# A causal attention layer with rotated positions, recast as one stream of two-head steps over four batches

## What was changed

`rope_layer` no longer loops over batches. A new class `Stream` walks 128 steps (4 batches, 4 groups of four heads, 2 pairs of heads, 4 query tiles); a step treats the two heads of a pair. Queries and keys of a pair lie in rows 0-63 and 64-127 of `qT` and `kT`, and the two score matmuls of a step contract 64 rows each and write two banks. Projections, turning of the input and multiplication by `wo` are jobs that share two PSUM banks with the turned probabilities, and are put between the steps; a group's queries and keys are projected and rotated while the group before is attended. Joining the rotated halves takes 16 operations of 32 rows for each group, where it took 8 of 32 and 4 of 64. The bias of the values is added when the output is copied, and the 1-row matmuls for it go. The negation of the maximum and the reciprocal act on two heads at once. Both normalisations' statistics for all batches are taken at the start.

```diff
+class Stream:
...
+    HEADS, TURN_LAG, VALUES_LAG = 2, 2, 3
+
+    def __init__(self, s, nk, steps, first, tail, keys, jobs, probs=6, turned=4, biased=4):
+        self.nk, self.steps, self.first, self.end = nk, steps, first, steps + tail
+        self.keys, self.jobs = keys, jobs
+        self.deep, self.width = nk // 512, min(nk, 512)
+        self.pairs = 2 // self.deep
+        self.scores = [s.ps(f"scores{i}", [P, nk]) for i in range(2 * self.pairs)]
+        self.ring = [s.ps(f"ring{i}", [P, 512]) for i in range(2)]
+        self.out = [s.ps(f"out_ps{c}", [P, S]) for c in range(2)]
...
+    def tensor(self, nc, pe, core, q, k, v, ready, values_ready, job):
+
+        def score(n):
+            ready(n)
+            if n >= self.pairs:
+                pe.wait_ge(self.maxed, 2 * (n - self.pairs + 1))
+            for h in range(self.blocks(n)):
+                k0, k1 = h * 512, min((h + 1) * 512, self.keys(n))
+                for j in range(2):
+                    last = nc.tensor.matmul(self.scores[n % self.pairs * 2 + j][:, k0:k1], q(n, j), k(n, j)[:, k0:k1],
+                                            start=True, stop=True)
+                    if h == self.blocks(n) - 1:
+                        last.then_inc(self.scored, 1)
+
+        def turn(n, j):
+            u = 2 * n + j
+            if j == 0:
+                pe.wait_ge(self.divided, n + 1)
+            for h in range(self.blocks(n)):
+                t = self.open(pe, ("turned", u, h))
+                k1 = min((h + 1) * 512, self.keys(n))
+                for at in range(h * 512, k1, P):
+                    last = nc.tensor.transpose(t[:, at - h * 512:at - h * 512 + P], self.probs[u % len(self.probs)][:, at:at + P], core.ident[:])
+                last.then_inc(self.filled, 1)
+
+        def values(n, part):
+            NT = self.keys(n) // P
+            if part == 0:
+                values_ready(n)
+                pe.wait_ge(self.kept, self.count(("turned", 2 * n + 1, self.blocks(n) - 1)))
+                if n >= 2 * QT and n % QT == 0:
+                    pe.wait_ge(self.out_kept, n // QT - 1)
+            for t in range(NT // 2) if part == 0 else range(NT // 2, NT):
+                for j in range(2):
+                    last = nc.tensor.matmul(self.out[n // QT % 2][64 * j:64 * j + 64, n % QT * P:(n % QT + 1) * P], v(n, j, t),
+                                            self.probsT[(2 * n + j) % len(self.probsT)][:, t * P:(t + 1) * P],
+                                            start=(t == 0), stop=(t == NT - 1))
+            if part == 1:
+                last.then_inc(self.valued, 1)
+
+        for n in range(self.first, self.end):
+            if self.alive(n):
+                score(n)
+            for j in range(2):
+                if self.alive(n - self.TURN_LAG):
+                    turn(n - self.TURN_LAG, j)
+                if self.alive(n - self.VALUES_LAG):
+                    values(n - self.VALUES_LAG, j)
+            for key in self.jobs(n):
+                job(key, self.open(pe, key)).then_inc(self.filled, 1)
...
+        for n in range(self.first, self.end):
+            for j in range(2):
+                if self.alive(n - self.TURN_LAG):
+                    copy(n - self.TURN_LAG, j)
+                if self.alive(n):
+                    exp(n, j)
+            done = n - self.VALUES_LAG - 1
+            if self.alive(done) and done % QT == QT - 1:
+                act.wait_ge(self.valued, done + 1)
+                keep(done // QT, self.out[done // QT % 2]).then_inc(self.out_kept, 1)
+            for key in self.jobs(n):
+                if self.uses[self.use[key]][0] == "kept":
+                    act.wait_ge(self.filled, self.use[key] + 1)
+                    job(key, self.bank(key)).then_inc(self.kept, 1)
+            extra(n)
...
+        def maximum(n):
+            for j in range(2):
+                u = 2 * n + j
+                dve.wait_ge(self.scored, u + 1)
+                if u >= len(self.biased):
+                    dve.wait_ge(self.exped, u - len(self.biased) + 1)
+                nc.vector.tensor_tensor_reduce(out=self.biased[u % len(self.biased)][:, 0:self.keys(n)],
+                                               in0=self.scores[n % self.pairs * 2 + j][:, 0:self.keys(n)],
+                                               in1=bias(n)[:, 0:self.keys(n)], scale=1.0, scalar=NEG, op0=ALU.add, op1=ALU.max,
+                                               accum_out=self.top[:, u % 8:u % 8 + 1])
+            dve.drain()
+            at = slice(2 * n % 8, 2 * n % 8 + 2)
+            nc.vector.tensor_scalar(self.neg[:, at], self.top[:, at], -1.0, None, ALU.mult).then_inc(self.maxed, 2)
+
+        def divide(n):
+            at = slice(2 * n % 8, 2 * n % 8 + 2)
+            dve.wait_ge(self.exped, 2 * n + 2)
+            nc.vector.reciprocal(self.inv[:, at], self.sums[:, at])
+            dve.drain()
+            for j in range(2):
+                row = self.probs[(2 * n + j) % len(self.probs)][:, 0:self.keys(n)]
+                last = nc.vector.tensor_scalar(row, row, self.inv[:, (2 * n + j) % 8:(2 * n + j) % 8 + 1], None, ALU.mult)
+            last.then_inc(self.divided, 1)
+
+        for n in range(self.first, self.end):
+            if self.alive(n):
+                maximum(n)
+            if self.alive(n - 1):
+                divide(n - 1)
+            extra(n)
...
+    SPAN, OS = 8, 10
+    groups = B * G
+    steps = groups * SPAN
+
+    def jobs(n):
+
+        k, at = n // SPAN + 1, n % SPAN
+        todo = []
+        if 0 <= k < groups:
+            if at == 2:
+                todo += [("k", k, 0), ("k", k, 1)]
+            if at in (3, 4):
+                todo += [("v", k, at - 3)]
+            if k % G == G - 1 and at in (5, 6) and k + 1 < groups:
+                todo += [("x", (k + 1) // G, at - 5)]
+        if n == -11:
+            todo += [("x", 0, 0), ("x", 0, 1)]
+        if at == 7 and (k + 1) < groups:
+            todo += [("q", k + 1, 0), ("q", k + 1, 1)]
+        if n >= SPAN * G and n % (SPAN * G) in range(4, 8) and n // (SPAN * G) <= B:
+            todo += [("proj", n // (SPAN * G) - 1, n % (SPAN * G) - 4)]
+        return todo
...
+        st = Stream(s, S, steps, -11, 8, lambda n: (n % QT + 1) * P, jobs)
...
+        qT, kT = [[s.sb(f"{n}{i}", [P, 2, S]) for i in range(2)] for n in ("q", "k")]
+        v = [s.sb(f"v{i}", [P, QT, 2 * P]) for i in range(2)]
...
+            def job(key, t):
+                kind, k, e = key
+                b, g = k // G, k % G
+                if kind == "x":
+                    pe.wait_ge(xn_ready, k + 1)
+                    for q in range(QT):
+                        last = nc.tensor.transpose(t[:, q * P:(q + 1) * P], xn[k % 2][:, q, e * P:(e + 1) * P], core.ident[:])
+                elif kind in ("q", "k"):
+                    if g == 0 and e == 0 and kind == "q":
+                        pe.wait_ge(st.kept, st.count(("x", b, 1)))
+                    for c in range(DC):
+                        m = 2 * g + e
+                        last = nc.tensor.matmul(t[:], wqk[:, 0 if kind == "q" else 1, c, m * P:(m + 1) * P], xnT[:, c, :],
+                                                start=(c == 0), stop=(c == DC - 1))
+                elif kind == "v":
+                    for h in range(2):
+                        at = slice((2 * e + h) * P, (2 * e + h + 1) * P)
+                        for c in range(DC):
+                            last = nc.tensor.matmul(t[:, h * 2 * P:(h + 1) * 2 * P], xnT[:, c, at], wv[:, c, g * 2 * P:(g + 1) * 2 * P],
+                                                    start=(c == 0), stop=(c == DC - 1))
+                else:
+                    if e == 0:
+                        pe.wait_ge(st.out_kept, KO * (k + 1))
+                    for c in range(KO):
+                        nc.tensor.matmul(t[:, 0:D], outT[(KO * k + c) % OS][:, e * P:(e + 1) * P], wo[:, c, :], start=(c == 0), stop=False)
+                    last = nc.tensor.matmul(t[:, 0:D], ones[:], bo[:], start=False, stop=True)
+                return last
...
-            with pe.Fori(0, B) as b:
...
+            st.tensor(nc, pe, core,
+                      lambda n, j: qT[n // SPAN % 2][64 * j:64 * j + 64, n // QT % 2, n % QT * P:(n % QT + 1) * P],
+                      lambda n, j: kT[n // SPAN % 2][64 * j:64 * j + 64, n // QT % 2, :],
+                      lambda n, j, t: v[n // SPAN % 2][:, t, n // QT % 2 * P + 64 * j:n // QT % 2 * P + 64 * j + 64],
+                      ready, values_ready, job)
...
+            def normalize(b):
+                t = xn[b % 2]
+                if b >= 2:
+                    dve.wait_ge(st.filled, st.use["x", b - 2, 1] + 1)
+                for q in range(QT):
+                    at = slice(b * QT + q, b * QT + q + 1)
+                    nc.vector.tensor_scalar(t[:, q, :], core.x[:, b * QT + q, :], mv[:, at, 0], rstd[:, at], ALU.subtract, ALU.mult)
+                dve.drain()
```

(146 more changed lines are left out.)

86 lines of the change are left out of this document (56 added, 30 removed).

## What the kernel has to compute

```python
xn = _rmsnorm(x, gamma1)          # x has been layer-normalised before
q = (xn @ q_w + q_b)              # 256 -> 1024, 16 heads of 64; k and v alike
q = _rope(q, theta)               # even and odd columns x1, x2:
k = _rope(k, theta)               #   [x1*cos - x2*sin, x1*sin + x2*cos]
scores = jnp.einsum('bhqd,bhkd->bhqk', q, k) * scale
scores = jnp.where(causal, scores, -jnp.inf)
attn = jax.nn.softmax(scores, axis=-1)
ctx = jnp.einsum('bhqk,bhkd->bhqd', attn, v)
attn_out = ctx @ o_w + o_b + xn
```

## Where the time went without the edit

| | |
|---|---|
| median of three runs | 5082.52 us |
| profiled execution, its own time | 5088.75 us |
| its span | 5086.6 us |
| mean granted TensorE clock | 0.883 |
| PE busy in the span | 3809.8 us (75%) |
| DVE busy in the span | 2728.0 us (54%) |
| ACT busy in the span | 2143.9 us (42%) |
| POOL busy in the span | 652.9 us (13%) |
| first transfer of this layer issued | 971.54 us from the span's start |
| last addition into `attn` begins | 1825.0 us from the span's start |

### One profiled run, no edit

One profiled execution on the slowest core, in us unless ns is written; L12 is line 12 of the kernel. 1 busy time (PEld: TensorE's weight loads), 2 busy tenths in 40 slices (PEclk: granted clock), 3 DMA queues, 4 the chain that ended last, 5 costly groups with the idle time before them and its releaser, 6 DMA issues. The chain is left out here.

```text
span 5086.6 us, 63184 instructions
## 1 busy us (share of the span) xinstructions
PE 3809.8 (75%) x21454; PEld 2084.7 (41%) x21454; DVE 2728.0 (54%) x6603; ACT 2143.9 (42%) x3749; POOL 652.9 (13%) x431
## 2 busy tenths in 40 slices
PE   6986999687877855660887878658837877876887
PEld 2433343244434443550455455458733221212444
DVE  4652777576565743223555555420026978885554
ACT  3552444343534411110545454312215766774554
POOL 0001000000000004223000000021123543441000
PEclk8997999799999967995999999869978988986887
DMA  3000000000000003772000000037733433441000
GB/s 124 1 7 31 1 1 1 35 1 1 1 1 1 1 6 105 211 212 83 5 1 5 6 1 1 1 126 273 280 131 115 156 115 126 138 147 49 1 0 16
DMA packets 149872, 320.49 MB, mean 63 GB/s; under 512 B 18376, under 2 KB 73977, under 8 KB 144570
## 3 DMA queue, kind: packets, MB, share of 16 engines
q1 hardware_dynamic: 125034, 172.61, 10.3%
q0 software_dynamic: 24528, 143.91, 8.5%
HBM read 277.66 MB, written 38.80 MB: 62 GB/s over the span
## 5 line engine op out<-in xcount | busy, mean ns | idle before, releaser
L1980 PE MATMUL l3x_rb<-l3x_tents,l3x_kv 128*32 128x512 f32 x2560 | 356.1, 659 | 185.0 <-ACT l3x_tents L2072 183.4
L2072 ACT ACTIVATE l3x_tents<-l3x_tents 128x2048 f32<-128x2048 f32 x240 | 454.9, 1916 | 4.6 <-DVE l3x_tents L2146 4.6
L2146 DVE TENSOR_SCALAR l3x_tents<-l3x_ixb,l3x_loc 128x2048 f32<-128x2048 f32 x320 | 428.7, 1386 | 28.2 <-DMA l3x_under<-spots 28.1
L1890 POOL TENSOR_SCALAR l3x_under<-l3x_under,l3x_bounds 128x512 f32<-128x512 f32 x80 | 290.6, 3634 | 360.9 <-DMA l3x_under<-spots 360.9
L308 DVE CUSTOM_DVE_ANT_0 l2x_biased<-l2x_scores,l2x_added 128x1024 f32<-128x1024 f32 x128 | 156.2, 1220 | 240.8 <-issue 233.2
L269 ACT ACTIVATE l2x_probs<-l2x_biased,l2x_neg_max 128x1024 f32<-128x1024 f32 x128 | 147.2, 1150 | 268.8 <-DVE l2x_neg_max L311 267.6
L663 ACT ACTIVATE lb_probs<-lb_tb,lb_mcol 128x512 f32<-128x512 f32 x256 | 175.0, 687 | 196.2 <-DVE lb_tb L733 107.7
L218 PE MATMUL l2x_scores<-l2x_kT,l2x_q_own 128*128 128x512 f32 x512 | 246.1, 606 | 6.9 <-ACT l2x_kT L1624 6.9
L717 DVE CUSTOM_DVE_ANT_0 lb_vb<-lb_vb,lb_added 128x512 f32<-128x512 f32 x256 | 176.1, 695 | 100.5 <-PE lb_vb L546 98.9
L1980 PEld LDWEIGHTS l3x_rb<-l3x_tents,l3x_kv 128*32 128x32 f32 x2560 | 63.6, 115 | 391.6 <-ACT l3x_tents L2072 253.4
L225 PE MATMUL l2x_probsT_ps<-core_ident,l2x_probs 128*128 128x128 f32 x1024 | 140.5, 282 | 111.2 <-ACT l2x_probsT L276 96.8
(11 more groups left out here) (566 smaller groups left out, 8363.5 us busy)
## 6 DMA issues: line engine op xcount, KB each, us to landing
l3x_ixb<-spots SPq DMA_DIRECT2D x80, 1024.0 KB, 4.9
l3x_under<-spots SPq DMA_DIRECT2D x320, 64.0 KB, 4.4
sent<-core_blank SPq DMA_DIRECT2D x1, 9984.0 KB, 31.7
l1e_xt<-sent SPq DMA_DIRECT2D x78, 128.0 KB, 4.5
made<-l1e_ys SPq DMA_DIRECT2D x78, 128.0 KB, 1.7
l2e_xt<-sent SPq DMA_DIRECT2D x39, 128.0 KB, 9.0
made<-l2e_ys SPq DMA_DIRECT2D x39, 128.0 KB, 1.7
setup_ctx<-in_ctx SPq DMA_DIRECT2D x1, 2048.0 KB, 8.5
```

Source lines behind the costliest of these rows:

```text
L1890: nc.gpsimd.tensor_scalar(under[u % IB][:], under[u % IB][:], bounds[:, 0:1], bounds[:, 1:2], ALU.max, ALU.min).then_inc(by_under, 1)
L1980: last = nc.tensor.matmul(t[32 * j:32 * (j + 1), :], kv[b % 2][:, n, HG * g + j, :], tents[u % TB][:, n, j, :], start=(n == 0), stop=False)
L2072: nc.scalar.activation(tents[u % TB][:, t].rearrange("p j q -> p (j q)"), tents[u % TB][:, t].rearrange("p j q -> p (j q)"), ACT.Relu).the ...
L2146: nc.vector.tensor_scalar(tents[u % TB][:, t].rearrange("p j q -> p (j q)"), ixb[u % IB][:].rearrange("p j q -> p (j q)"), loc[:, t:t + 1] ...
```

## On the chip

The kernel now needs 2.6% less time.

The changed kernel took 4950.37 us (median of 4 runs, 4932.59 to 4960.33), the kernel before 5079.09 us (4 runs, 5061.02 to 5093.77). The ratio is 0.9744, 95% interval 0.9702 to 0.9787: 2.6% faster, about 130 us.

The account below looks back on a forecast made before the run. With stages overlapped, the larger engine sum and uneven steps bound the layer: 170 us a batch, 680 for four, plus 20 us at each end, against 832; about 110 us saved, 100 taken, giving 4982 us, between 4935 and 5040.

Parts of the forecast that it names:

- The stages alternate, and none fills an engine: In the old layer, about 208 us a batch: projection, attention and output stages alternate, so no engine fills its time.
- Engine sums of a batch: Busy time per batch: TensorE falls from 166 to about 137 us; VectorE stays at 130, near 148 with drains and gaps.
- The 160 us that I had counted as real score time: Old score matmuls: records' 199 us include overlap, 160 counted real, so halving them saves about 20 us a batch.
- 170 us a batch: Stream: estimated time per batch with stages laid over each other, 5.3 us a step, 680 us for four batches.
- the allowance for uneven steps and waits: Stream: room above TensorE's 137 and VectorE's 148 us with drains and gaps, up to 170 us a batch.
- the 208 us that I took for each: Old layer: time taken for every batch, 832 us for the four, against which the saving was reckoned.
- The 10 us that I took off my sum for waits not seen: Whole kernel: the sum saved about 110 us; 100 was taken, to allow for unseen waits.
- The score pairs as a gain of about 20 us a batch: Score matmuls: two 64-row matmuls run at once, TensorE loses half its score time, about 20 us a batch.
- More joins on VectorE: Key rotation: 64 more joins at 0.685 us, 11 us a batch on VectorE, given back by pairing the small operations.
- The rival, ring waits and missing concurrency: Stream: pairs not concurrent, TensorE waits on rotations and ring banks; 6.9 us a step, layer 50 us more, 5130 us; slower 0.03.
- the 40 us for start and tail: Layer's ends: first group's projection and rotation, and the last output tiles, stand alone at 20 us each.

## Afterwards

### Why the prediction was right, and where a step of it failed

The main cause is that projection and rotation now run beside the attention. With everything else of the change kept, but a group's projections and rotation put in one place between the groups, the layer took 817.2 us instead of 709.2 us (before: 852.6 us) and the whole kernel 0.9974 of the time before instead of 0.9744. TensorE then waited 16 times, 137.6 us in all, for the rotated keys. That kernel stops once a group and not once a batch as the old one, and still multiplies by `wo` beside the attention, so 108 us is not an exact share. The smaller parts of the change (folded bias, joined operations, early statistics), the paired score matmuls and that multiplication have the other 35.4 us of the layer between them; the value bias matmuls alone, put back, cost 22.7 us.

- **Forecast.** I had forecast 4982 us, between 4935 and 5040; 4950 us came. The saving was put at 100 us and was 130. That it came this close is in part luck, since two terms of the sum were wrong in opposite directions, as said below.
- **The stages alternate, and none fills an engine.** This held. In the layer TensorE was busy for 659 of 854 us before; in the stream it is busy for 551 of 625 us. Of the 143 us that the layer lost, 65 are busy time of TensorE (659 to 594 over the whole layer) and the rest is idle time that went.
- **Engine sums of a batch.** I had put TensorE at about 137 us a batch, the old 166 us less 20 for the scores and 9 for the value bias. This was too low. The stream alone gives 137.7 us (550.69 / 4), but it leaves out the first group's start and the last output tiles, which the 137 us contain; with them it is (18.32 + 550.69 + 25.14) / 4 = 148.5 us. The two terms were not too large in their own rows: the scores' busy time fell from 199.1 to 108.4 us, 22.7 us a batch, and the 35.9 us of value bias went. (The 160 us that I had counted as real score time stand in no row; 199.1 us already counts records that overlap once, as 512 of 478 ns would be 244.7 us.) But other groups of the same instructions became longer, the value matmuls from 99.2 to 122.1 us and the query and key projections from 128.1 to 141.4 us; why is open. VectorE was put at 130 us busy and is about 125, 119.3 of it in the stream (477.26 / 4).
- **170 us a batch.** This term was mis-sized: 156.4 us came. The error was in the allowance for uneven steps and waits. With start and tail I had forecast 720 us, 548 of them TensorE busy and 172 not; from the first matmul to the last output tile it took 25.8 + 625.4 + 28.5 = 679.7 us, 594 of them busy and 86 not. Too little busy time and twice the idle time made up for one another in part. Four batches at 14 us each are 54 us. Against them stands that the old kernel's last batch was shorter than the 208 us that I took for each, 194.1 us, which makes the saving 14 us smaller, and that the start and the tail took 25.8 and 28.5 us where I had put 20 each. The 10 us that I took off my sum for waits not seen were not needed either.
- **The score pairs as a gain of about 20 us a batch.** I had counted the two score matmuls of a step, 64 rows each and side by side, as 20 us a batch less on the path. Here a step failed. The pairs do run at once: two matmuls over 384 keys take 0.92 us together and 1.56 us with padded queries. On the path this brings next to nothing. With the scores padded to 128 rows again, inside the stream, the layer took 713.9 us instead of 709.2, and the ratio was 0.9739 against 0.9744. With the pairs TensorE spends much of the freed time waiting for VectorE's divisions: before the turnings of the probabilities it stood idle for 36.3 us with pairs and 6.4 us without. Of TensorE's busy time in the stream the pairs save 32.7 us against padded scores, not 80 (4 * 20), and the stream became 7.1 us shorter by them. I had taken "TensorE has the larger sum" for "TensorE sets the time". Without the 20 us my sum would have been 190 us a batch, and the padded stream took 632.5 / 4 = 158.1. In the old staged order the pairs with their joins made the layer 20.8 us shorter.
- **What a page says of the pairs.** The Trainium skill, "TensorE: Matmul & The Clock Gate", section "Part 3: Packing small matmuls", says that matmuls of few rows run concurrently in distinct row groups. The trace agrees: 0.92 us for two matmuls in two row groups, against 1.56 us for two over all 128 rows. "TensorEngine Tiling (Array Packing)" of the Trainium skill, section "PSUM Bottleneck", says that such packing speeds up TensorE but not the engines that empty its banks. The trace agrees for VectorE's pass over the score banks, which was busy for 115.5 us with pairs and 118.3 us with padded scores. That this pass set the pace is not shown.
- **More joins on VectorE.** The price was right: 87.3 us for the keys where it was 43.9, at 0.682 us for each join of 32 rows. I had set it off against the paired small operations, and these did fall, from 78.7 to 41.8 us for the negations and reciprocals. In the stream the joins are not free, all the same: leaving out 65.6 us of them made the layer 46.8 us shorter. So the pairs may well cost more than they bring. With padded scores and the keys joined in 64 rows I estimate a layer of 679 us, from the 713.9 us with padded scores and the 53.3 us that 65.6 us of joins were worth there; this was not run.
- **The rival, ring waits and missing concurrency.** I had named a slower way: the pairs do not run together, TensorE waits for every rotation and every bank of the ring (the two PSUM banks that turned probabilities and projections share), a step takes 6.9 us and the kernel 5130 us. It did not come about; a step took 625.4 / 128 = 4.9 us. One part of it did: before the query and key projections TensorE stood idle for 36.3 us until ScalarE had emptied a bank of the ring, about half of its 74.7 idle us in the stream. The sum of that rival was wrong too. 128 steps of 6.9 us are 883 us, and with the 40 us for start and tail that the forecast has, they are 91 us more than 832, not 50.

What stays open is why, with the joins thinned out, the pairs still bring nothing: 584.1 us with them and 583.7 us without from first to last score matmul, though TensorE is busy for 532.5 us with them and 562.4 us without. Open too is how the 35.4 us divide.

### What to carry to other kernels

Where stages alternate between engines, look first at what each engine's sum over all stages would allow; moving the next group's preparation between the steps of the current one gave about three quarters of the layer's gain here. A matmul made twice as fast is worth only what its successor does not wait for: look at what ends the wait of the next operation on the same engine, and price what the faster form asks of other engines (here 64 more joins). To find what limits a stream, take a known amount of work off one engine and add some to the other, and compare how much of it comes through.

### What I had not expected of the hardware

The same instructions took longer beside shorter score matmuls. With pairs the 640 turnings had a mean of 303 ns, with padded scores 286 ns. The granted clock of the stream was 0.95 against 0.96; this is less than the 6% between the means, and what makes the rest is open. In the changed kernel the clock was at the lower of its two levels, 1.2 GHz, in whole stretches inside the stream, as here from 1630 us on, after 10 us in which TensorE was busy for 6.60 us:

```profile
1620.00:1630.00 10.00, 6.60 (x52) 3.60 (x50) 9.37 (x27) 3.81 (x13) 0.00 (x0) 0.89 0.00 0
1630.00:1640.00 10.00, 8.21 (x40) 4.93 (x42) 4.71 (x22) 6.16 (x18) 0.00 (x0) 0.50 0.01 2
```

In the kernel with the jobs in one place, where TensorE stands still 16 times, the stream's mean was 0.87:

```profile
1026.30:1762.00 735.70, 571.89 (x3095) 324.81 (x3095) 482.81 (x1409) 316.61 (x884) 0.00 (x0) 0.87 0.00 1
```

Some of the 108 us that this kernel lost is thus slower matmuls and not the waits alone. Its stream is 110.3 us longer than that of the changed kernel, and for 21.2 us of that TensorE is busy, 571.9 instead of 550.7 us: the same score pairs were busy for 117.6 us instead of 108.4 us, the turnings for 139.5 us instead of 124.8 us.

```profile
L407 PE MATMUL l1r_ring<-core_ident,l1r_probs 128*128 128x128 f32 x640 | 139.5, 333 | 20.1 <-DVE l1r_probs L497 20.0
...
L394 PE MATMUL l1r_scores<-l1r_k,l1r_q 64*128 64x384 f32 (+3 forms) x512 | 117.6, 542 | 137.6 <-DVE l1r_k L1239 137.6
```
